# Half transposes in row tiles: a two-sequence attention and mixture kernel

## The chip, the cores and the metric

One Trainium2 chip; the program runs on eight cores, two sequences each, and no core talks to another. The metric is the device time of the slowest core in microseconds.

## The reference

The input x is 16 sequences of 512 tokens of 128 numbers, float32. Four layers follow each other; each takes a layer norm of the stream and adds its result to the stream:

```
x = x + attn_a(layernorm(x))   # 16 heads of 64, causal softmax; returns its input + out @ Wo
x = x + ffn(layernorm(x))      # 8 experts of 128x128, top 2 by gate, dense products
x = x + attn_b(layernorm(x))   # 16 heads of 8, scores * exp(-alpha*|i-j|), softmax, @ Wo.T + bo
x = x + ffn(layernorm(x))
```

## The kernel before, in words

A core's two sequences are two lanes, l = 0 and 1. The kernel writes out one program per engine by hand; `run` lays the same list of slots over all of them: a head, 64 units of attention A and a tail with the experts, then a head, 64 units of attention B and a tail. Lane 1 runs OFFSET = 4 slots behind lane 0. Order between engines is by semaphores only, and each engine works through its own list in order.

A unit is one head and one tile of 128 queries. In attention A unit n is head n // 4, query tile i = n % 4, with 128 (i + 1) keys. At its slot n TensorE makes the scores in three products of float32r parts, `scores_a` (L1098), 64 rows of contraction; when both lanes are in A the two lanes' products alternate and lie in opposite halves of the rows (`both_a`). VectorE adds the mask and takes the maximum (L825), ScalarE takes the exponential with its row sum (L555), VectorE the reciprocal (L816), GpSimd scales (L419), and three slots later (LAG = 3) TensorE transposes the unit in blocks of 128x128 (`turn_a`, L1113) and ScalarE copies it out (L547). Every fourth slot a lane projects one more part c of queries or keys with `project_part` (L970 to L972, into bank O): ScalarE rounds it to float32r (`keep_part`, L526), VectorE subtracts to get the rest (`split_part`, L696); parts 0 and 1 belong to the head of A, parts 2 to 15 to the units. Every eighth slot a lane multiplies values by the probabilities of two heads (L1078).

In attention B sixteen heads of 8 numbers are taken four at a time (a quad). Queries and keys of a quad, split in high and low parts, are brought into four row groups of 32 by four DMAs (`stack`, L357, on SP's queue), and GpSimd pads them to one head (`pad_keys`, L409), so that the scores of one head are one product over 128 rows (L1181). VectorE multiplies by the decay and takes the maximum (L879), GpSimd shifts (L428), TensorE transposes in four blocks (L1192), and ScalarE takes the exponential on the way out of PSUM (L582). Every eight units a lane multiplies values by probabilities (L1156), every sixteen it turns a quad of results (L1164).

A lane has three PSUM banks R and one bank O. In both attentions scores and transposed blocks go round the three banks:

```
def scores_bank(l, n):
    return R[l][2 * n % len(R[l])]

def turned_bank(l, stage, m):
    return R[l][(2 * (m + LAG[stage]) + 1) % len(R[l])]
```

In the head of B, slot 6 makes queries and keys (L1044), slot 7 copies them and makes the values, slot 8 splits them on VectorE (L842, L844), and from slot 10 GpSimd pads the first four heads; the head has 12 slots.

Of the kernel before, what the change touches and what calls it, by code (L numbers as in the profile page):

```python
# [19 lines left out]
P = 128  # L20
# [6 lines left out]
A, B = 0, 1  # L27
# [21 lines left out]
K_SLOTS = QUAD  # L49
# [30 lines left out]
PAD_FIRST_AT = 10  # L80
PAD_AT = [11, 13, 15, 17]
STACK_AT = [0, 5, 7, 23]

HEAD_SLOTS = [8, PAD_FIRST_AT + 2]
# [15 lines left out]
def unit_b(n):  # L100

    quad, half, head, tile = n // (2 * GROUP), n // GROUP % 2, n // 2 % QUAD, n % 2
    return quad, head, 2 * half + tile


def hybrid_kernel(nc, x, wq_t, wk_t, wv, wo, bwq_t, bbq, bwk_t, bbk, bwv_t, bbv, bwo_t, bbo, alpha,
# [5 lines left out]
    with ctx:  # L112
# [22 lines left out]
        head_rows = sb("head_rows", [P, QUAD])  # L135
# [42 lines left out]
        parts = sbs("parts", [P, QUADS + 2, SEQ], f32r)  # L178
        q_hi, q_lo = [t[:, 0:2, :] for t in parts], [t[:, 2:4, :] for t in parts]
        x_hi, x_lo = [t[:, 4, :] for t in parts], [t[:, 5, :] for t in parts]  # L180
        q_stack, k_stack = [t[:, 0:QUADS, :] for t in parts], [t[:, QUADS:QUADS + 2, :] for t in parts]
        k_pad = sbs("k_pad", [P, K_SLOTS, SEQ], f32r)
        k_hi, k_lo = [t[:, 0:2, :] for t in k_pad], [t[:, 2:4, :] for t in k_pad]
# [18 lines left out]
        R = [[pb(f"R{l}{n}") for n in range(3)] for l in LANES]  # L202
# [29 lines left out]
        qa_psum, qa_ready, qa_split = sems("qa_psum"), sems("qa_ready"), sems("qa_split")  # L232
# [7 lines left out]
        stacked, k_padded = [[sem(f"stacked{l}{g}") for g in range(QUADS)] for l in LANES], sems("k_padded")  # L240
# [44 lines left out]
        def scores_bank(l, n):  # L285
            return R[l][2 * n % len(R[l])]

        def turned_bank(l, stage, m):
            return R[l][(2 * (m + LAG[stage]) + 1) % len(R[l])]

# [27 lines left out]
        def _(sp):  # L318
# [10 lines left out]
            sp.dma_start(head_rows[:, :], c_head).then_inc(l_const, 16)  # L329
# [15 lines left out]
            def stack(l, g):  # L345

                feats = slice(ROW * g, ROW * g + ROW)
                if g == 0:

                    sp.wait_ge(halves_ready[l], 2)  # L350
                if g >= 2:

                    sp.wait_ge(k_padded[l], QUAD * (g - 1))
                k_place = QUADS + g % 2
# [19 lines left out]
        def _(pool):  # L374
# [23 lines left out]
            def pad_keys(l, g, hh):  # L398

                if (g, hh) == (0, 0):  # L400
                    pool.wait_ge(l_const, 16 * 4)
                pool.wait_ge(stacked[l][g], REPS * 16)
                head = QUAD * g + hh
                if head >= K_SLOTS:

                    quad, place = (head - K_SLOTS) // QUAD, (head - K_SLOTS) % QUAD
                    pool.wait_ge(sb_done[l], 2 * GROUP * quad + GROUP + 2 * place + 2)
                hold(pool, pool_passed)
                nc.gpsimd.tensor_scalar(k_pad[l][:, head % K_SLOTS, :], k_stack[l][:, g % 2, :].bitcast(f32), head_rows[:, hh:hh + 1], 1.0,  # L409
                                        ALU.mult, ALU.mult).then_inc(k_padded[l], 1)  # L410
# [39 lines left out]
            def tail_a(l, k):  # L450
                if k == NORM_AT[A] + 1:
                    inverse_deviation(l, A, 1)

            def head_b(l, k):
# [5 lines left out]
                if k >= PAD_FIRST_AT:  # L460
                    pad_keys(l, 0, k - PAD_FIRST_AT)

            def full_step_b(l, n):
                step_b(l, n)

                if n < 2:
                    pad_keys(l, 0, n + 2)
# [848 lines left out]
```

## Time and profile before

| | us |
|---|---|
| median of three runs | 425.18 (425.15 to 426.43) |
| the profiled execution's own time | 425.79 |
| its span, slowest core | 423.8 (cores 420.7 to 423.8, clock 0.974 to 0.983) |
| head, 0 to 24 | 24 |
| attention A's units, 24 to 196 | 172 |
| tail of A with the experts, head of B, 196 to 256 | 60 |
| attention B's units, 256 to 383 | 127 |
| tail of B with the experts, 383 to 424 | 41 |

Busy shares of the span: TensorE's matmuls 90%, its weight loads 67%, ScalarE 63%, VectorE 59%, GpSimd 46%. The stretches are read off where the units' instructions begin and end. A matmul's record lasts longer than its place in the array, since consecutive ones overlap and their ends are modelled: distances from start to start tell more than lengths. A weight load's record (PEld) begins where the load begins. "issue" as releaser is a wait for nothing that the profile shows.

### The profile page before, as it was taken

Reading aid. Unit: us, or ns where it says so; the run is one execution under the profiler, and the core shown is the slowest. Engines: PE = TensorE matmul, PEld = TensorE weight load, DVE = VectorE, ACT = ScalarE, POOL = GpSimd, SP = SyncE. Lnnn points to the kernel's source line nnn. Section 1 sums busy time; section 2 is a strip of 40 time slices with the busy share of each in tenths; the row PEclk is TensorE's granted clock in tenths of the full one; section 3 lists DMA queues with packets and bytes.
Section 4 is the critical chain, followed back from the end, with each engine's and each line's share of the span. In section 5 each row is a group of like instructions: output and inputs, shape, how many; then the busy total and the mean of one; then the engine's idle time right before and its main releaser. Section 6 shows DMA issues by size and latency. Waiting matters only on the chain.

```text
span 423.8 us, 9034 instructions; the slowest of 8 cores (420.7 to 423.8 us)
## 1 busy us (share of the span) xinstructions
PE 383.0 (90%) x2868; PEld 283.0 (67%) x2868; DVE 248.0 (59%) x985; ACT 267.1 (63%) x692; POOL 196.2 (46%) x315
## 2 busy tenths in 40 slices
PE   1599998999999999999899757999999999996996
PEld 1466665566656655666788735887787877864885
DVE  1866744543554445430358776877686776834684
ACT  1368987988888888884036432676575675662364
POOL 1623433433343434441000339999799798640000
PEclk9999999999999999999999996999999999998699
DMA  7710000000000000000000028203000000000001
GB/s 168 208 39 2 0 2 2 1 2 0 2 2 1 3 2 0 2 1 2 2 0 2 1 57 183 61 23 79 2 3 2 1 3 1 2 2 2 1 2 50
DMA packets 10990, 9.68 MB, mean 23 GB/s; under 512 B 2336, under 2 KB 8384, under 8 KB 10944
## 3 DMA queue, kind: packets, MB, share of 16 engines
q1 hardware_dynamic: 9600, 8.25, 8.0%
q10 hardware_dynamic: 1344, 0.85, 0.8%
q8 instruction: 24, 0.39, 0.4%
q14 instruction: 22, 0.18, 0.1%
HBM read 4.38 MB, written 0.52 MB: 12 GB/s over the span
## 4 chain that ended last, share of the span: by engine, by line
PE 72%; DVE 7%; ACT 7%; issue 6%; POOL 5%; DMA 2%; SPq 0%; DVEq 0%; POOLq 0%; ACTq 0%
PE R L1192 13%; PE O L1078 9%; PE R L1181 7%; PE R L1113 7%; PE O L1156 7%; PE R L1098 7%; ACT units L555 4%; PE O L970 3%; PE O L1143 3%; PE O L972 2%; PE O L971 2%; POOL units L419 2%; DMA tokens<-in 2%; PE O L1008 2%; PE R L970 2%
## 5 line engine op out<-in xcount | busy, mean ns | idle before, releaser
L419 POOL TENSOR_SCALAR units<-units,inverse_sum 128x128 f32<-128x128 f32 (+3 forms) x128 | 67.8, 535 | 107.7 <-DVE inverse_sum L816 107.7
L825 DVE CUSTOM_DVE_ANT_0 units<-R,causal 128x128 f32<-128x128 f32 (+3 forms) x128 | 61.3, 480 | 82.0 <-issue 71.2
L582 ACT ACTIVATE probs_t<-R 128x512 f32<-128x512 f32 x128 | 75.5, 600 | 51.9 <-PE R L1192 46.4
L879 DVE CUSTOM_DVE_ANT_0 units<-R,decay 128x512 f32<-128x512 f32 x128 | 85.6, 691 | 34.8 <-issue 29.7
L428 POOL TENSOR_SCALAR units<-units,max_b 128x512 f32<-128x512 f32 x128 | 87.7, 703 | 16.0 <-DVE max_b L879 15.7
L1192 PE MATMUL R<-ident,units 128*128 128x128 f32 x512 | 77.7, 275 | 1.8 <-DVE max_b L879 1.4
L555 ACT ACTIVATE units<-units,neg_max 128x128 f32<-128x128 f32 (+3 forms) x128 | 72.9, 570 | 5.0 <-DVE neg_max L825 5.0
L1192 PEld LDWEIGHTS R<-ident,units 128*128 128x128 f32 x512 | 63.2, 142 | 12.6 <-issue 4.4
L1181 PE MATMUL R<-k_pad,parts 128*128 128x512 f32 x128 | 62.2, 493 | 4.3 <-POOL k_pad L409 4.3
L547 ACT ACTIVATE probs_t<-R 128x128 f32<-128x128 f32 (+3 forms) x128 | 55.7, 440 | 4.3 <-PE R L1113 4.3
L1113 PE MATMUL R<-ident,units 128*128 128x128 f32 x320 | 53.8, 288 | 4.8 <-POOL units L419 2.7
L1098 PE MATMUL R<-k_pad,parts 64*128 64x384 f32 (+3 forms) x384 | 49.6, 350 | 1.7 <-ACT probs_t L547 1.6
L1113 PEld LDWEIGHTS R<-ident,units 128*128 128x128 f32 x320 | 33.8, 141 | 23.5 <-issue 10.9
L1098 PEld LDWEIGHTS R<-k_pad,parts 64*128 64x128 f32 x384 | 30.8, 187 | 16.7 <-issue 13.5
L384 POOL TENSOR_TENSOR rstd<-var_eps,minus_half 128x4 f32<-128x4 f32 x8 | 8.2, 1027 | 68.0 <-DVE var_eps L710 68.0
L1078 PE MATMUL O<-probs_t,tokens 128*64 128x512 f32 (+3 forms) x256 | 38.0, 439 | 0.0
L1181 PEld LDWEIGHTS R<-k_pad,parts 128*128 128x128 f32 x128 | 24.8, 197 | 10.7 <-issue 9.8
L1156 PE MATMUL O<-probs_t,heads_a 128*32 128x256 f32 x512 | 30.9, 382 | 0.0
L1078 PEld LDWEIGHTS O<-probs_t,tokens 128*64 128x64 f32 x256 | 17.0, 136 | 19.6 <-issue 16.7
L555 ACT ACTIVATION_READ_ACCUMULATOR units<-units,neg_max 128x1 f32 x128 | 26.3, 205 | 0.0
L409 POOL TENSOR_SCALAR k_pad<-parts,head_rows 128x512 fp32r<-128x512 f32 x32 | 22.3, 700 | 6.3 <-DMA parts<-heads_a 6.3
L534 ACT ACTIVATE heads_a<-O 128x512 f32<-128x512 f32 x16 | 9.6, 599 | 20.7 <-PE O L1078 20.7
(135 smaller groups left out, 557.9 us busy)
## 6 DMA issues: line engine op xcount, KB each, us to landing
parts<-heads_a SPq DMA_DIRECT2D x32, 128.0 KB, 2.4
heads_a<-in SPq DMA_DIRECT2D x2, 512.0 KB, 9.2
tokens<-in SPq DMA_DIRECT2D x2, 256.0 KB, 6.8
probs_t<-in ACTq DMA_DIRECT2D x2, 256.0 KB, 6.7
probs_t<-in SPq DMA_DIRECT2D x2, 256.0 KB, 9.4
wo_sb<-in SPq DMA_DIRECT2D x1, 512.0 KB, 10.6
out<-tokens SPq DMA_DIRECT2D x4, 128.0 KB, 1.9
decay<-in SPq DMA_DIRECT2D x1, 448.0 KB, 6.7
```

The costliest lines, as they stand in the source:

```text
L419: nc.gpsimd.tensor_scalar(probs_a[l][:, m % P_SLOTS[A], 0:cols], probs_a[l][:, m % P_SLOTS[A], 0:cols], inverse_sum[l][:, m:m + 1], 1.0, A ...
L428: nc.gpsimd.tensor_scalar(logits_b[l][:, m % P_SLOTS[B], :], logits_b[l][:, m % P_SLOTS[B], :], -1.0, max_b[l][:, m:m + 1], ALU.mult, ALU. ...
L555: nc.scalar.activation(probs_a[l][:, e % P_SLOTS[A], 0:cols], probs_a[l][:, e % P_SLOTS[A], 0:cols], ACT.Exp, scale=-1.0, bias=neg_max[l][ ...
L582: nc.scalar.activation(probs_tb[l][:, t // 2 % PT_SLOTS_B, :, P * (i % 2):P * (i % 2) + P], turned_bank(l, B, t)[:, :].rearrange("p (j q) ...
L825: nc.vector.tensor_tensor_reduce(out=probs_a[l][:, n % P_SLOTS[A], 0:cols], in0=scores_bank(l, n)[:, 0:cols], in1=causal[:, SEQ - cols:SEQ ...
L879: nc.vector.tensor_tensor_reduce(out=logits_b[l][:, e % P_SLOTS[B], :], in0=scores_bank(l, e)[:, :], in1=decay[:, first:first + SEQ], scal ...
L1078: mm = nc.tensor.matmul(O[l][DK * hh:DK * hh + DK, P * j:SEQ], v_a[l][:, j, DK * (h % V_HEADS):DK * (h % V_HEADS) + DK], probs_t[l][:, h % ...
L1098: mm = nc.tensor.matmul(scores_bank(l, n)[:, 0:cols], q[rows, slot, queries], k[rows, slot, 0:cols], start=(which == 0), stop=(which == 2))
L1113: mm = nc.tensor.transpose(turned_bank(l, A, m)[:, P * j:P * j + P], probs_a[l][:, m % P_SLOTS[A], P * j:P * j + P], ident[:, :])
L1156: mm = nc.tensor.matmul(O[l][ROW * hh:ROW * hh + ROW, HALF * half:HALF * half + HALF], v_b[l][:, j, QUAD * g + hh:QUAD * g + hh + 2, :].re ...
L1181: nc.tensor.matmul(scores_bank(l, n)[:, :], q_stack[l][:, g, P * i:P * i + P], k_pad[l][:, (QUAD * g + hh) % K_SLOTS, :], start=True, stop ...
L1192: mm = nc.tensor.transpose(turned_bank(l, B, m)[:, P * j:P * j + P], logits_b[l][:, m % P_SLOTS[B], P * j:P * j + P], ident[:, :])
```

## The change

The transposes of both attentions are made in halves of 64 rows: one half of a block's rows is a tile of the array of its own, takes 64 columns of the identity and writes a bank of its own. In A the halves alternate block by block (`turn_in_turn`), in B four of one tile and then four of the other (`turn_halves`), beginning with the tile that the unit's scores don't use. Scores of B become products over 64 rows: a head has 32 rows of data and 32 rows of zeros, so `pad_keys`, its mask and its constant go, the quad's rows are zeroed once (`zero_rows`), and `stack` issues 16 DMAs of 8 rows where it issued four of 32. The heads of a quad are taken in another order in lane 1 (`head_at`). A lane's banks are divided anew: in A two for scores, and one pair of banks in which both lanes' turned halves lie; in B one for scores and two for the halves of one unit. The waits follow from it. In A's units VectorE rounds the parts itself (`round_and_split_part`). The head of B has 10 slots, and the second, third and fourth quads are stacked at other slots.

```diff
-STACK_AT = [0, 5, 7, 23]
+STACK_AT = [0, 5, 18, 34]
-HEAD_SLOTS = [8, PAD_FIRST_AT + 2]
+HEAD_SLOTS = [8, 10]
...
+def head_at(l, place):
+    return place ^ l
...
+        scores_a_banks = [[R[0][0], R[1][1]], [R[1][0], R[1][2]]]
...
+        def scores_bank(l, stage, n):
+            return R[l][0] if stage == B else scores_a_banks[l][n % 2]
+        def turned_a(l, blocks):
+            return banks[0][:, 1:3, SEQ // 2 * l:SEQ // 2 * l + HALF_P * blocks]
+        def turned_b(l):
+            return banks[l][:, 1:3, 0:HALF_P * TILES]
+        def turned_before(l, stage, at):
+            return min(max(at - OFFSET * l - LAG[stage], 0), UNITS)
...
             def stack(l, g):
-                for r in range(REPS):
-                    rows, q_half, k_half = slice(ROW * r, ROW * r + ROW), r // 2, 2 + r % 2
-                    sp.dma_start(parts[l][rows, g:k_place + 1:k_place - g, :].bitcast(f32),
-                                 qk_parts[l][feats, q_half:k_half + 1:k_half - q_half, :]).then_inc(stacked[l][g], 16)
+                for hh in range(QUAD):
+                    feats = slice(ROW * g + HD * hh, ROW * g + HD * hh + HD)
+                    tile = 2 * (g % 2) + hh // 2
+                    for r in range(REPS):
+                        first, q_half, k_half = HALF_P * (hh % 2) + HD * r, r // 2, 2 + r % 2
+                        sp.dma_start(parts[l][first:first + HD, tile:tile + 7:6, :].bitcast(f32),
+                                     qk_parts[l][feats, q_half:k_half + 1:k_half - q_half, :]).then_inc(stacked[l][g], 16)
...
+            def zero_rows(l):
+                pool.wait_ge(sa_done[l], UNITS)
+                nc.gpsimd.memset(q_stack[l][:, :, :].bitcast(f32), 0.0).then_inc(rows_zeroed[l], 1)
...
+            def copy_turned(l, n, other):
                 t = n - LAG[A] - 1
                 if 0 <= t < UNITS:
                     act.wait_ge(ta_done[l], t + 1)
+                    if 0 <= other - LAG[A] - 1 < UNITS:
+                        act.wait_ge(ta_done[1 - l], other - LAG[A])
...
+            def both_a(n):
+                for l in LANES:
+                    copy_turned(l, n[l], n[1 - l])
+                for l in LANES:
+                    rest_a(l, n[l])
...
+            def round_and_split_part(l, c):
+                dve.wait_ge(qa_psum[l], c + 1)
+                nc.vector.tensor_copy(part_hi(l, c), part_bank(l, c)[:, :]).then_inc(part_rounded[l], 1)
+                dve.wait_ge(part_rounded[l], c - 1)
+                nc.vector.tensor_tensor(part_lo(l, c), part_bank(l, c)[:, :], part_hi(l, c).bitcast(f32), ALU.subtract).then_inc(qa_split[l], 1)
...
                 if n % TILES == 1 and n // TILES + 2 < HEADS_A:
-                    split_part(l, n // TILES + 2)
+                    round_and_split_part(l, n // TILES + 2)
...
             def scores_a(units):
-                    if n >= LAG[A] + 2:
-                        pe.wait_ge(pta_ready[l], n - LAG[A] - 1)
-                    elif n >= len(R[l]):
-                        pe.wait_ge(max_ready[l], n - len(R[l]) + 1)
+                    if n >= 2:
+                        pe.wait_ge(max_ready[l], n - 1)
...
+            def turn_halves(to, of, blocks, first):
+                for a, half in enumerate((first, 1 - first)):
+                    rows = slice(HALF_P * half, HALF_P * half + HALF_P)
+                    for j in range(blocks):
+                        mm = nc.tensor.transpose(to[:, half, HALF_P * j:HALF_P * j + HALF_P], of[rows, P * j:P * j + P], ident[rows, rows])
+            def turn_in_turn(to, of, blocks):
+                for j in range(blocks):
+                    for half in range(2):
...
+            def turn_a(n, lanes):
+                at = max(n[l] + OFFSET * l for l in lanes)
+                for l in LANES:
+                    if turned_before(l, A, at):
+                        pe.wait_ge(pta_ready[l], turned_before(l, A, at))
+                for l in lanes:
+                    m = n[l] - LAG[A]
+                    pe.wait_ge(norm_ready[l], m + 1)
+                    turn_in_turn(turned_a(l, i + 1), probs_a[l][:, m % P_SLOTS[A], :], i + 1).then_inc(ta_done[l], 1)
...
             def step_b(l, n):
                 if n < UNITS:
+                    g, place, i = unit_b(n)
+                    hh = head_at(l, place)
-                        pe.wait_ge(stacked[l][g], REPS * 16)
+                        pe.wait_ge(stacked[l][g], QUAD * REPS * 16)
-                    if n >= LAG[B] + 2:
-                        pe.wait_ge(ptb_ready[l], n - LAG[B] - 1)
+                    if n >= 1:
+                        pe.wait_ge(decayed[l], n)
+                    first = 1 - hh % 2
+                    rows, tile = slice(HALF_P * (hh % 2), HALF_P * (hh % 2) + HALF_P), 2 * (g % 2) + hh // 2
+                    nc.tensor.matmul(scores_bank(l, B, n), q_stack[l][rows, tile, P * i:P * i + P], k_stack[l][rows, tile, :],
                                      start=True, stop=True).then_inc(sb_done[l], 1)
                 m = n - LAG[B]
                 if 0 <= m < UNITS:
                     pe.wait_ge(shifted[l], m + 1)
+                    if m >= 1:
+                        pe.wait_ge(ptb_ready[l], m)
+                    turn_halves(turned_b(l), logits_b[l][:, m % P_SLOTS[B], :], TILES, first).then_inc(tb_done[l], 1)
```

## Rows read from the trace of the kernel before

**Rows 1.** Windows: busy us (x count) of each engine, clock, DMA share, GB/s.

```profile
24.00:196.00 172.00, 164.44 (x1119) 106.41 (x1119) 85.75 (x419) 144.91 (x442) 67.58 (x128) 0.99 0.01 2
```

**Rows 2.** Timeline, one period of A: start us, us, instruction, idle before.

```profile
108.00 2.37 PE L1078 MATMUL O<-probs_t,tokens 128*64 128x512 f32 x16
...
111.44 0.69 DVE L825 CUSTOM_DVE_ANT_0 units<-R,causal 128x512 f32<-128x512 f32 x1 [2.90 <-issue]
...
113.12 0.19 PEld L970 LDWEIGHTS O<-parts,wqk_hi 128*128 128x128 f32 x1
...
114.73 0.42 PEld L1098 LDWEIGHTS R<-k_pad,parts 64*128 64x128 f32 x6 [0.36 <-issue]
...
115.87 0.69 DVE L696 TENSOR_TENSOR k_pad<-O,k_pad 128x512 fp32r<-128x512 f32 x1
...
117.57 0.42 PEld L1113 LDWEIGHTS R<-ident,units 128*128 128x128 f32 x4 [0.35 <-POOL units L419]
...
118.16 0.20 PEld L1078 LDWEIGHTS O<-probs_t,tokens 128*64 128x64 f32 x4 [0.17 <-issue]
```

**Rows 3.** Timeline of the units of B; last, their row of the page.

```profile
256.97 0.08 DVE L879 DVE_READ_ACCUMULATOR2_ANT max_b<- 128x1 f32 x1
...
257.11 0.29 PEld L1181 LDWEIGHTS R<-k_pad,parts 128*128 128x128 f32 x1 [0.80 <-DVE max_b L879]
...
264.72 5.43 POOL L428 TENSOR_SCALAR units<-units,max_b 128x512 f32<-128x512 f32 x8
...
267.04 0.19 PEld L1181 LDWEIGHTS R<-k_pad,parts 128*128 128x128 f32 x1
...
267.67 0.08 DVE L879 DVE_READ_ACCUMULATOR2_ANT max_b<- 128x1 f32 x1
...
267.73 0.69 DVE L879 CUSTOM_DVE_ANT_0 units<-R,decay 128x512 f32<-128x512 f32 x1
...
L582 ACT ACTIVATE probs_t<-R 128x512 f32<-128x512 f32 x128 | 75.5, 600 | 51.9 <-PE R L1192 46.4
```

**Rows 4.** Chain that ended last: products of B, five double periods apart.

```profile
280.36 1.86 PE O L1156 x32
...
357.31 1.86 PE O L1156 x32
```

**Rows 5.** Timeline of a change of shape and a burst of transposes in A.

```profile
93.22 0.28 PE L1098 MATMUL R<-k_pad,parts 64*128 64x256 f32 x2
...
93.43 0.20 PEld L1113 LDWEIGHTS R<-ident,units 128*128 128x128 f32 x2
...
93.43 0.44 PE L1113 MATMUL R<-ident,units 128*128 128x128 f32 x2
```

**Rows 6.** Groups by line: busy us, mean ns, idle before.

```profile
L842 DVE CAST heads_a<-probs_t 128x512 fp32r<-128x512 f32 x4 | 1.7, 417 | 0.0
```

**Rows 7.** Timeline of SP's queue; last, issues with KB each and us to landing.

```profile
15.86 1.44 SPq L337 DMA_DIRECT2D be_sb<-in  x4
...
17.74 0.43 SPq L339 DMA_DIRECT2D bk_sb<-in  x1
...
251.35 1.24 SPq L357 DMA_DIRECT2D parts<-heads_a  x2
...
parts<-heads_a SPq DMA_DIRECT2D x32, 128.0 KB, 2.4
```

**Rows 8.** Timeline of the head of B; last, a row of windows.

```profile
248.31 1.10 PE L1044 MATMUL R<-probs_t,bq_sb 128*128 128x512 f32 x2 [0.78 <-ACT probs_t L503]
...
249.92 0.75 SPq L357 DMA_DIRECT2D parts<-heads_a  x1
...
251.92 0.69 DVE L844 TENSOR_TENSOR heads_a<-probs_t,heads_a 128x512 fp32r<-128x512 f32 x1
...
261.04 0.78 PE L1181 MATMUL R<-k_pad,parts 128*128 128x512 f32 x1
...
255.40:262.20 6.80, 5.59 (x16) 3.82 (x17) 4.04 (x12) 1.20 (x2) 6.14 (x10) 0.50 0.79 179
```

More of the change, by code:

```diff
@@ L48 @@
 PT_SLOTS_B = 5
-K_SLOTS = QUAD
 V_ROW = ROW // 2
@@ L100, in unit_b @@
 def unit_b(n):
-    quad, half, head, tile = n // (2 * GROUP), n // GROUP % 2, n // 2 % QUAD, n % 2
-    return quad, head, 2 * half + tile
+    quad, half, place, tile = n // (2 * GROUP), n // GROUP % 2, n // 2 % QUAD, n % 2
+    return quad, place, 2 * half + tile
+def head_at(l, place):
+    return place ^ l
 def hybrid_kernel(nc, x, wq_t, wk_t, wv, wo, bwq_t, bbq, bwk_t, bbk, bwv_t, bbv, bwo_t, bbo, alpha,
@@ L198, in hybrid_kernel @@
         heads_b = [t.rearrange("p i (h d) -> p i h d", d=HD) for t in normed]
-        R = [[pb(f"R{l}{n}") for n in range(3)] for l in LANES]
+        banks = [ctx.enter_context(nc.psum_tensor(f"R{l}", [P, 3, SEQ], f32)) for l in LANES]
+        R = [[t[:, n, :] for n in range(3)] for t in banks]
+        scores_a_banks = [[R[0][0], R[1][1]], [R[1][0], R[1][2]]]
         O = [pb(f"O{l}") for l in LANES]
@@ L661, in tail_b @@
                 mixture(l, B, k)
-            run(head_a, step_a, tail_a, head_b, step_b, tail_b)
+            run(head_a, step_a, tail_a, head_b, step_b, tail_b, both_a)
         @block.vector
@@ L1097, in scores_a @@
                         q, k = (q_lo if which == 2 else q_hi)[l], (k_lo if which == 1 else k_hi)[l]
-                        mm = nc.tensor.matmul(scores_bank(l, n)[:, 0:cols], q[rows, slot, queries], k[rows, slot, 0:cols], start=(which == 0), stop=(which == 2))
+                        mm = nc.tensor.matmul(scores_bank(l, A, n)[:, 0:cols], q[rows, slot, queries], k[rows, slot, 0:cols], start=(which == 0), stop=(which == 2))
                         if which == 2:
                             mm.then_inc(sa_done[l], 1)
-            def turn_a(l, n):
-                m = n - LAG[A]
-                if 0 <= m < UNITS:
+            def turn_halves(to, of, blocks, first):
[3 more added lines that the diff above has]
+                        mm = nc.tensor.transpose(to[:, half, HALF_P * j:HALF_P * j + HALF_P], of[rows, P * j:P * j + P], ident[rows, rows])
+                return mm
@@ new lines, in turn_in_turn @@
+            def turn_in_turn(to, of, blocks):
+                for j in range(blocks):
+                    for half in range(2):
+                        rows = slice(HALF_P * half, HALF_P * half + HALF_P)
+                        mm = nc.tensor.transpose(to[:, half, HALF_P * j:HALF_P * j + HALF_P], of[rows, P * j:P * j + P], ident[rows, rows])
+                return mm
+            def turn_a(n, lanes):
[5 more added lines that the diff above has]
+                    m = n[l] - LAG[A]
```

120 lines of the change are left out of this document (39 added, 81 removed).

## The prediction

> **What bounds the kernel now.** I read the page's busy shares and slices, then the windows, then the chain of waits, and for each of the two attentions the timeline of one repeating period. In attention A ScalarE is busy 144.9 of 172 us and TensorE's records cover 164.4 [rows 1], but a covered engine is not a full one, so the chain of a period must be walked. The probability-value products (16 matmuls of L1078) mark a period: they come every four steps of two units, sixteen periods in all.
>
> One such period, 108.0 to 118.2, closes as a chain [rows 2]. Products from 108.00, scores of 512 columns (L1098) behind them; VectorE starts their maxima at 111.44, takes lane 0's, then lane 1's reciprocal, GpSimd scales lane 1's probabilities, TensorE transposes them and starts the projection at 113.12; the projection runs to the next scores at 114.73; VectorE takes lane 0's maximum, then at 115.87 the split of lane 0's query or key part (L696, 0.69 us), then lane 1's reciprocal; GpSimd scales 512 columns; TensorE's four transposes of lane 1 start at 117.57 and the next products at 118.16. ScalarE's rounding of the parts (L526) is not on it: it is over before VectorE comes to the split. So TensorE waits inside the period (the row at 117.57 waited for GpSimd), and what VectorE does between 114.73 and 116.6 lengthens the period one for one.
>
> In attention B a unit takes 0.67 us: eight of GpSimd's shifts of logits (L428, 0.70 each, one per unit) take 5.43 us, and it is itself full at that pace, while TensorE's scores and four transposes just fit beside it [rows 3]. The products of two half quads (L1156, 1.86 us each) and one turn of a quad come per 16 units; from 280.36 to 357.31 that is five times 15.4 us [rows 4].
>
> **Attention A, the halves.** Two things get cheaper. First the transposes. In a burst the second matmul starts 0.11 us after the first (0.44 for two, one of them 0.33 long with its first load exposed), but the second weight load starts only 0.06 us after the first (0.20 for two that last 0.14 each) [rows 5]. So a transpose is set by streaming 128 columns of the identity, 0.109 us, and its load needs 0.056. Half the rows need 64 columns, 0.055 us. That row tiles run side by side the scores show: six loads of 64 rows in 0.42 us with 0.19 each is three pairs 0.11 us apart [rows 2]. A block of two halves is then about 0.058 us against 0.109; 20 blocks per period, 1.0 us. Second, the turn between shapes. The last score matmul pair (record 0.28) began at 93.22, its 256 columns stream in 0.11, and the next load, of 128 rows, began at 93.43; inside one shape the next load begins with the matmul, so each change of shape costs about 0.2 us [rows 5]. Scores and halves now have one shape: of 32 changes in four periods 12 go, 0.6 us a period. If TensorE's work set the period this would be 1.6 us of it.
>
> A rule of the Trainium skill speaks against the halves. TensorE: Matmul & The Clock Gate, section LDWEIGHTS, says that a load's time follows its columns and not its rows, 128 columns at 1.2 GHz. By it a half's load costs 0.107 us, as a whole's would; the trace's 0.06 us between two loads of whole blocks is half of that figure, and I go by the trace. The same page's reorder window would let both tiles load at once, so a block would cost 0.11 and the first saving would be 0 in place of 1.0.
>
> It is not TensorE's work that sets the period. Walking the same chain with the change: products to first maxima, the same; turn of lane 1 to projection, two blocks cheaper by 0.1 but now a change of shape, +0.15; projection to scores, the same; then VectorE rounds lane 0's part itself before its split. The trace has no such copy from PSUM. The bounds are VectorE's cast from SBUF, 0.42, and the two-operand split from PSUM, 0.69 [rows 2, 6]; I take 0.6, nearest to the one that reads PSUM. Four blocks of lane 1 before the products: -0.15. Sum +0.6 us, bounds +0.4 and +0.7. The second round (lane 1's) falls under the products. Fourteen periods carry parts: +8.4 (5.6 to 9.8); in the last three or four no part is projected, TensorE's saving shows, -1.2 to -1.5. The lone pair of banks for both lanes' transposed blocks makes TensorE wait for ScalarE's copies of the step before; two copies of 512 columns are 1.2 us by L582's 0.60 [rows 3]; they lie beside the stretches of the chain from scores to transposes (1.7 us to 113.12, 2.8 to 117.57) and cost nothing while ScalarE, two roundings a period lighter, keeps up. **A: +7 us (3 to 9).**
>
> **Attention B, the units.** TensorE gets far cheaper: the load (0.11), four halves of the other tile beside the stream of 512 columns (0.21) and four more halves, about 0.5 us a unit at most. But there is one scores bank a lane now: scores n wait for VectorE's read of n-1. The loop of a lane: load of the scores at 267.04 to the start of VectorE's row at 267.73, 0.69; that row to the end of its accumulator read, 0.62 + 0.08 = 0.70; from there to the load that waited for it 0.06 (256.97 + 0.08 to 257.11) [rows 3]. 1.45 us for one unit of each of two lanes, 0.72 a unit against 0.67. The one turned bank gives a second loop: load to last half 0.5, drain 0.2, ScalarE's 0.60, two semaphores 0.1: 1.4, just under it; if it were the longer, 1.55, 0.775 a unit. Between products, 16 x 0.05 = +0.8. The products then cost less, since a loop has slack: before, 15.4 - 16 x 0.67 = 4.7 for two and the quad; now about 1.85 each and 0.4, 4.1. Net +0.2 per 16 units, eight times, about +2, bounds -2 (loop at VectorE's 0.62, GpSimd's 0.67 binding) and +7 (0.775). The 32 paddings of keys go (GpSimd, 0.70 each), off the path. **B units: +3 us (-2 to +7).**
>
> **Head of B, the stacking.** This is the large term. A quad of a lane was four DMAs of 32 rows; it is sixteen of 8 rows. SP needs 0.64 us from one to the next (two in 1.24, the last 0.60) [rows 7]. The nearest small one, 8 rows of 512 B, comes every 0.36 us (four in 1.44). Mine have 2 KB rows in two planes as the large; I scale the large by the small's share (0.30 of 0.43 for 128 rows) and take 0.44, bounds 0.33 and 0.64. Landing takes 2.4. Lane 0: issue starts at 249.92 [rows 8]; 249.92 + 0.15 + 15 x 0.44 + 2.4 = 259.1 (257.4 to 262.1) for its first scores, before 255.4 (the stretch that the last of rows 8 begins with).
>
> Then lane 1. The head is two slots shorter (10 for 12), so when TensorE stands at lane 0's first unit, lane 1 is at slot 6 of its head: its query and key products (L1044) now lie behind that wait on TensorE's queue, where before they ran at 248.31. From there to the end of the fourth split was 4.3 us (252.61) [rows 8]. The granted clock was 0.50 from 255.40 after TensorE had stood idle since 251.2 [rows 8]; it will be there again, which makes four matmuls of 0.43 twice as long, and lane 0's first two decays stand between: 6 to 8 us, I take 7.5. Then 0.15 + 15 x 0.44 + 2.4 + 0.1 = 9.2 again. Lane 1's first scores: 259.1 + 7.5 + 9.2 = 275.8, before 261.0 [rows 8]. Lane 0 is at unit 4 in both, so all the rest of B moves by 14.8 (10 to 21); plus 1 for a restart at 1.2 GHz after the longer idle. Later quads: SP is done with both second quads some 22 us (at 0.64) after lane 1's start and the first is wanted at 18, at 0.44 it lands at 6; nothing. Zeroing the rows lies in the tail of A, where GpSimd has next to nothing to do, long before the stacking. **Head: +16 us (11 to 22).**
>
> The sum against the profiled execution's own time, 425.8 (span 423.8 and 2.0 around it, 0.6 above the median): 425.8 + 7 + 3 + 16 = 451.8, against the median 451. I say 450.
>
> **Rivals.** (1) TensorE's work does set the periods of A: its records cover 96% of A [rows 1]. Then 16 periods give back 1.6 us each, 26, and the whole is 425.8 + 16 + 3 - 26 = 419, faster. It decides from a saving in A of 19 us on. Against it: the closed chain. (2) Small DMAs issue at 0.33: the head costs 11 and the time is 445. (3) Halves in one tile load 0.11 apart, as the scores' loads do [rows 2], and B issues four of one tile in a row, so eight take 0.88 in place of 0.46; the turned loop becomes 1.85 us, 0.92 a unit, 128 x 0.2 = +26: 476. This is what the rule of the skill's TensorE page, named above, would do here. (4) The chain of A has slack that I missed and the round is hidden: 444.
>
> **How the numbers follow.** The main case 0.5, (1) 0.17, (2) 0.13, (3) 0.06, (4) 0.14. (1) with the cheaper DMAs gives 414. The range 434 to 467 holds the main case with its bounds, (2) and (4). 0.3% is about what a measurement of this kernel can tell from no change. Faster 0.17, within it 0.04 (rival 1 halfway), slower 0.79.
>
> **What would show it.** Right: sixteen L357-like issues back to back before B, TensorE idle for some 8 us twice (before lane 0's first scores and before lane 1's), periods of A at 11 us where parts are projected, transposes of lane 1 waiting for GpSimd there, weight loads of B's scores 1.44 us apart within a lane, released by VectorE. Wrong: A's periods at 9 us; the second idle missing or under 5 us; halves 0.1 us apart within one tile; a copy of VectorE well under 0.4 us.

## The result, and the profile after

The changed kernel takes 489.43 us (median of 4 runs, 486.77 to 490.69) against 425.43: ratio 1.149, 95% interval 1.144 to 1.154. Forecast were 450 and a range of 434 to 467: the sign is right, the size is not; 64 us were lost where 25 were forecast. The profiled execution has a span of 485.0 us, 61.2 more than before, where the terms of the forecast sum to 26. In some executions the cores of one die show a lower clock and the time is longer; the ratios below leave those out, so the medians of e5 and e11, with two of four such, stand above what their ratios say.

First the page: the span, the busy shares, the granted clock in 40 slices, and the groups of the scores of B, of the halves in B and A, of ScalarE's copies in A, and the issues.

```profile
span 485.0 us, 10744 instructions; the slowest of 8 cores (471.7 to 485.0 us)
PE 384.7 (79%) x3700; PEld 284.1 (59%) x3700; DVE 267.2 (55%) x1013; ACT 258.5 (53%) x664; POOL 178.3 (37%) x285
PEclk9988999988999989878999956558999999998599
L1220 PE MATMUL R<-parts 64*128 64x512 f32 x128 | 65.9, 540 | 37.4 <-DMA parts<-heads_a 26.0
L1123 PEld LDWEIGHTS R<-ident,units 64*128 64x128 f32 x1024 | 69.4, 147 | 3.8 <-issue 3.3
L1131 PE MATMUL R<-ident,units 64*128 64x64 f32 x640 | 40.6, 239 | 31.0 <-POOL units L423 17.4
L542 ACT ACTIVATE probs_t<-R 128x128 f32<-128x128 f32 (+3 forms) x128 | 49.2, 433 | 27.1 <-PE R L1131 27.0
parts<-heads_a SPq DMA_DIRECT2D x128, 32.0 KB
```

Two things are new. The granted clock falls again and again to half (1.2 of 2.4 GHz), in the middle of A too, in all for 103 us of this core's span against 22 before. And TensorE waits 26.0 us for the stacked rows. I cut the slowest core's span at marks that both traces have (first score load of A, first row of its fifteenth burst of products, first stacking DMA, first and last decay of B):

```
stage                          before (core 2)   after (core 1)   change   forecast
A: first scores to 15th burst      176.0             204.1         +28.1      +7
to first stacking DMA               49.3              49.0          -0.3       0
that DMA to first decay of B         6.4              14.6          +8.1      +3.7
first to last decay of B           121.0             144.1         +23.1     +15 (lane 1 +11, units +3, restart +1)
tail                                46.4              48.3          +1.9       0
```

One turn of A after, the counterpart of [rows 2], from its timeline (start us, us, instruction, [idle before and who ended it]):

```profile
101.40 0.42 PEld L1114 LDWEIGHTS R<-parts 64*128 64x128 f32 x6 [0.36 <-issue]
101.76 0.50 PEld L1131 LDWEIGHTS R<-ident,units 64*128 64x128 f32 x12
102.17 0.48 PEld L1114 LDWEIGHTS R<-parts 64*128 64x128 f32 x6
102.55 0.69 DVE L709 CAST parts<-O 128x512 fp32r<-128x512 f32 x1
103.27 0.69 DVE L711 TENSOR_TENSOR parts<-O,parts 128x512 fp32r<-128x512 f32 x1
103.44 0.36 PEld L1131 LDWEIGHTS R<-ident,units 64*128 64x128 f32 x8 [0.78 <-ACT probs_t L542]
103.95 0.41 DVE L840 CUSTOM_DVE_ANT_0 units<-R,causal 128x256 f32<-128x256 f32 x1
104.98 0.48 PEld L1131 LDWEIGHTS R<-ident,units 64*128 64x128 f32 x8 [1.18 <-POOL units L423]
105.58 1.12 PE L1093 MATMUL O<-probs_t,tokens 128*64 128x512 f32 x2
```

The mechanism is the one foreseen: the round (L709, 0.69, and 0.72 to the split) stands behind lane 0's scores, and lane 1's halves then wait for GpSimd (1.18). The halves are as cheap as forecast too: twelve weight loads, six blocks, in 0.50 us, the two loads of a block at once and the next two 0.06 us behind them, and no idle time between them and the scores on either side.

The head of B after, the counterpart of [rows 8]: issues, scores and decays from its timeline.

```profile
278.00 11.78 SPq L370 DMA_DIRECT2D parts<-heads_a  x16
291.61 0.76 PE L1220 MATMUL R<-parts 64*128 64x512 f32 x1 [16.07 <-DMA parts<-heads_a]
292.55 0.69 DVE L894 CUSTOM_DVE_ANT_0 units<-R,decay 128x512 f32<-128x512 f32 x1 [14.05 <-issue]
300.06 13.79 SPq L370 DMA_DIRECT2D parts<-heads_a  x19
313.51 0.79 PE L1220 MATMUL R<-parts 64*128 64x512 f32 x2 [9.91 <-DMA parts<-heads_a]
```

Both idle stretches of TensorE are there, 16.07 and 9.91 us where some 8 each were foreseen: sixteen DMAs need 11.78 us, 0.73 from one to the next, where I had 0.44. Lane 1's first scores come 21.9 us behind lane 0's (291.6, 313.5), before 5.6 (255.4, 261.04) [rows 8]: 16.3 of B's 23.1.

### The profile page after: what moved, and what is told of

Read it like the earlier page. It is cut to its first block and busy times, and to the rows that moved or that the text cites. A ratio compares the mean times of both kernels' runs of the same rounds, so it can differ in the third digit from the quotient of the medians.

```text
span 485.0 us, 10744 instructions; the slowest of 8 cores (471.7 to 485.0 us)
## 1 busy us (share of the span) xinstructions
PE 384.7 (79%) x3700; PEld 284.1 (59%) x3700; DVE 267.2 (55%) x1013; ACT 258.5 (53%) x664; POOL 178.3 (37%) x285
## 5 line engine op out<-in xcount | busy, mean ns | idle before, releaser
L1220 PE MATMUL R<-parts 64*128 64x512 f32 x128 | 65.9, 540 | 37.4 <-DMA parts<-heads_a 26.0
L1123 PE MATMUL R<-ident,units 64*128 64x64 f32 x1024 | 81.9, 236 | 1.5 <-ACT probs_t L590 1.5
L1123 PEld LDWEIGHTS R<-ident,units 64*128 64x128 f32 x1024 | 69.4, 147 | 3.8 <-issue 3.3
L1131 PE MATMUL R<-ident,units 64*128 64x64 f32 x640 | 40.6, 239 | 31.0 <-POOL units L423 17.4
L542 ACT ACTIVATE probs_t<-R 128x128 f32<-128x128 f32 (+3 forms) x128 | 49.2, 433 | 27.1 <-PE R L1131 27.0
L1131 PEld LDWEIGHTS R<-ident,units 64*128 64x128 f32 x640 | 31.4, 145 | 43.9 <-POOL units L423 20.6
L1220 PEld LDWEIGHTS R<-parts 64*128 64x128 f32 x128 | 25.2, 199 | 53.3 <-issue 34.8
L1114 PE MATMUL R<-parts 64*128 64x384 f32 (+3 forms) x384 | 49.8, 351 | 1.4 <-DVE neg_max L840 1.3
L1093 PE MATMUL O<-probs_t,tokens 128*64 128x512 f32 (+3 forms) x256 | 50.0, 544 | 0.8 <-issue 0.7
L1114 PEld LDWEIGHTS R<-parts 64*128 64x128 f32 x384 | 31.6, 191 | 12.9 <-issue 9.4
L1093 PEld LDWEIGHTS O<-probs_t,tokens 128*64 128x64 f32 x256 | 21.2, 166 | 27.2 <-issue 24.0
L1192 PE MATMUL O<-probs_t,heads_a 128*32 128x256 f32 x512 | 33.6, 407 | 0.0
L1192 PEld LDWEIGHTS O<-probs_t,heads_a 128*32 128x32 f32 x512 | 15.9, 117 | 11.2 <-issue 2.8
## 6 DMA issues: line engine op xcount, KB each, us to landing
wo_sb<-in SPq DMA_DIRECT2D x1, 512.0 KB, 12.5
```

The lines of the kernel that those rows point to most:

```text
L1093: mm = nc.tensor.matmul(O[l][DK * hh:DK * hh + DK, P * j:SEQ], v_a[l][:, j, DK * (h % V_HEADS):DK * (h % V_HEADS) + DK], probs_t[l][:, h % ...
L1114: mm = nc.tensor.matmul(scores_bank(l, A, n)[:, 0:cols], q[rows, slot, queries], k[rows, slot, 0:cols], start=(which == 0), stop=(which == 2))
L1123: mm = nc.tensor.transpose(to[:, half, HALF_P * j:HALF_P * j + HALF_P], of[rows, P * j:P * j + P], ident[rows, rows])
L1131: mm = nc.tensor.transpose(to[:, half, HALF_P * j:HALF_P * j + HALF_P], of[rows, P * j:P * j + P], ident[rows, rows])
L1192: mm = nc.tensor.matmul(O[l][ROW * hh:ROW * hh + ROW, HALF * half:HALF * half + HALF], v_b[l][:, j, QUAD * g + hh:QUAD * g + hh + 2, :].re ...
L1220: nc.tensor.matmul(scores_bank(l, B, n), q_stack[l][rows, tile, P * i:P * i + P], k_stack[l][rows, tile, :], start=True, stop=True).then_i ...
```

## The experiments

**What does VectorE's rounding cost alone?** e1 is the kernel before with only this edit; e2 is the changed kernel without it.

```
e1   scalar: -  if n % TILES == 1 ...: keep_part(l, n // TILES + 2)
     vector: -  split_part(l, n // TILES + 2)
             +  round_and_split_part(l, n // TILES + 2)
e2   the same lines turned round, in the changed kernel
```

> The kernel before, with VectorE's rounding of the twelve later parts of each lane as the only change; ScalarE no longer rounds them. If the rounding lies on the chain that sets A's period (theory 1, as in the prediction), each of 14 periods grows by what the cast takes beyond what ScalarE's round cost, so 425.4 becomes 431 to 436. If it is covered by other work (rival), the time stays within 1.5 us of 425.4. If freeing ScalarE is worth more than VectorE pays, it falls below 424.

> The changed kernel, with ScalarE rounding the parts as before. If VectorE's rounding (0.69 us, 28 times in the changed kernel, one lane's behind the other's) is a third of A's 28 us, this gives 479 to 482 against 489.4. If A's loss comes from elsewhere (half transposes, shared turned banks, the clock), it stays at 487 to 491. If longer idle stretches of TensorE are what brings the half clock, and the rounding makes them, it falls to 465 to 475.

e1: 439.34, ratio 1.031 (1.029 to 1.033), +13.7. e2: 466.54, ratio 1.095 (1.093 to 1.097), 22.9 below the changed kernel. So one edit costs 13.7 beside whole transposes and 22.9 beside halves: it is on the chain, and the halves make something of it dearer. e2 landed in the branch that puts this down to the clock. e1 lies above its expectation (which speaks of twelve parts a lane; the edit takes all fourteen). Its products of A show why: in the core before, the first burst comes 27.4 us after the first scores and the fifteenth 148.6 us later; in e1 33.0 and 155.9. That is +5.6 ahead of the first burst and +7.3 behind it. The distances between bursts split the 7.3 (sums in us of the ten periods that carry rounds and of the last four, which carry none; a dash where half clock falls into them):

```
                        ten periods    last four
before (core 2)            109.5          39.2
e1 (core 4)                116.8          39.2
e2 (core 4)                108.0            -
e3 (core 5)                115.9          42.7
e4 (core 5)                116.6          41.0
after (core 0)               -            40.7
```

So a period with rounds costs 0.73 more in e1, and there are ten such, not fourteen: of the 28 rounds of both lanes seven lie ahead of the first burst, twenty in these ten periods, and the last costs nothing. The prediction had no price for the first seven. Of their 5.6 us some 1.4 are half clock: this core of e1 has 6.8 us of it there, the core before 3.4, and e1's cores with 3.4 reach the first burst after 31.5 to 31.7. Ahead of that burst VectorE is asked for both lanes' parts close together (timeline of e1):

```profile
35.35 0.69 DVE L699 CAST k_pad<-O 128x512 fp32r<-128x512 f32 x1
36.07 0.69 DVE L701 TENSOR_TENSOR k_pad<-O,k_pad 128x512 fp32r<-128x512 f32 x1
36.68 0.41 DVE L830 CUSTOM_DVE_ANT_0 units<-R,causal 128x256 f32<-128x256 f32 x1
37.02 0.69 DVE L699 CAST parts<-O 128x512 fp32r<-128x512 f32 x1
37.74 0.69 DVE L701 TENSOR_TENSOR parts<-O,parts 128x512 fp32r<-128x512 f32 x1
38.70 0.37 POOL L419 TENSOR_SCALAR units<-units,inverse_sum 128x128 f32<-128x128 f32 x1 [5.98 <-DVE inverse_sum L821]
39.13 0.33 PE L1118 MATMUL R<-ident,units 128*128 128x128 f32 x1 [1.62 <-POOL units L419]
```

No burst of products lies under lane 1's round here; both rounds stand ahead of the reciprocal for which GpSimd and then TensorE wait. e9 asks whether it is these first parts:

```
e9   vector: (round_and_split_part if n // TILES + 2 < 6 else split_part)(l, n // TILES + 2)
     scalar: keep_part only from part 6 on
```

> The kernel before, with VectorE rounding only the first four of the fourteen later parts of each lane; ScalarE rounds the other ten as before. In the kernel where VectorE rounds all fourteen, the first products come 5.6 us later relative to the first scores, and each of the 14 periods that follow takes 0.52 us more. If that reading is right, this kernel costs 5.6 plus about 0.5 us: 431.0 to 432.5. If the cost is one and the same for every part, it is 4/14 of 13.7: 429.0 to 430.0.

431.54, ratio 1.016 (1.014 to 1.018): +6.4 for 4 of the 14 parts, in the range of the reading (431.0 to 432.5) and above the 3.9 of an even share. Its trace puts 4.8 of it into A (slowest core, as much half clock as before): 4.5 ahead of the first burst and 0.3 behind it.

**Do halves let the clock fall, or the waits for the shared turned banks?** e3 turns whole blocks in A (lane 0 in one of the two banks, lane 1 in the other), e4 also drops the waits for the other lane, e5 keeps halves and does each twice.

```
e3   -  for half in range(2): ... transpose(to[:, half, HALF_P * j: ...], of[rows, ...], ident[rows, rows])
     +  transpose(to[:, P * j:P * j + P], of[:, P * j:P * j + P], ident[:, :])
e4   -  act.wait_ge(ta_done[1 - l], ...)      and pta_ready of the other lane on TensorE
e5   +  turn_in_turn(...)                      ahead of the one that signals
```

> The changed kernel with whole 128-row transposes in attention A; lane 0 turns into one of the two banks and lane 1 into the other, and all waits stay as they are. If half transposes are what lets TensorE's granted clock fall so often in A (rival), the half-clock stretches of A shrink from about 41 us to about 7 and the time falls by 12 to 18 us, to 471 to 477. If the shared waits or the rounding make the loss (theories 1 and 2), the time stays within 4 us of 489.4.

> As the kernel beside it (whole transposes in A), and each lane's turn waits only for its own lane's copy and ScalarE's copy only for its own lane's turn, which separate banks allow. If the shared turned banks cost A about 8 us (theory 2), this is 6 to 10 us below the kernel beside it. If those waits only fill time in which something else is late, it is within 2 us of it.

> The changed kernel, with every half transpose of attention A done twice (the same blocks into the same places, signalled after the second time): TensorE's columns and rows at work per unit are then those of whole transposes, in the form of halves. Nothing is gained by it but work. If it is the work that halves save which lets the granted clock fall (theory), the half-clock stretches of A shrink from 41 us to under 10 and the time falls, to 473 to 480, though TensorE does more. If it is the form (64-row tiles) that the clock follows, they stay at about 41 us and the time rises by the added work that lies on the chain, to 492 to 500.

e3: 475.55 (1.117, 1.115 to 1.119), 13.9 less, as expected if halves let the clock fall. e4: 473.40 (1.111, 1.110 to 1.113), only 2.2 less than e3, 1.7 of it in the last four periods: the waits for the shared banks (theory 2 of the expectations) are out as a main cause, at least with whole blocks. e5: 1.123 (1.121 to 1.125), about 478.1 by its ratio: TensorE turns every block twice and the kernel gets about 11 us faster. The windows of A, each on the core named (length, busy us and count of TensorE and of its loads, then the others; PEclk is the third last column). The changed kernel, core 0 (its A begins 1.1 us behind this window's start and is as long), then core 1:

```profile
22.30:214.80 192.50, 156.67 (x1473) 106.79 (x1473) 105.38 (x448) 138.09 (x419) 70.76 (x130) 0.96 0.01 2
24.90:229.00 204.10, 168.94 (x1477) 112.98 (x1477) 104.42 (x446) 137.99 (x417) 70.78 (x130) 0.90 0.01 2
```

e5, core 0, whole A:

```profile
25.10:220.30 195.20, 171.51 (x2119) 125.54 (x2118) 104.57 (x446) 137.84 (x417) 70.74 (x130) 0.98 0.01 2
```

The first two rows are one program in one execution, 11.6 us apart. The cores differ in how long A ran at half clock, 13.7 us and 41.0. Taking that for every core from its own clock records gives this table (core with least, core with most half clock; A as in the stage table):

```
                                      A us, at half      A us, at half
before                                174.8,  0.0        176.2,  3.4
e1 round alone                        187.4,  3.4        188.9,  6.8
after                                 192.5, 13.7        206.1, 44.4
e2 halves, no round                   178.7,  6.8        184.3, 20.5
e3 whole, round                       190.3,  3.4        192.0,  6.8
e5 halves twice, round                194.3,  3.4        195.6,  6.8
e14 halves twice, no round            185.1,  3.4        185.3,  3.5
```

Five kernels have the A of the changed one (it, e6, e7, e8, e13). A line through their 40 cores is A = 185.9 + 0.43 x (us at half), correlation 0.98. Through the 16 cores of e2 and e10 it is 175.7 + 0.41 x. The values at zero are read off the lines below their lowest cores (13.7 and 6.8 us at half). By them halves alone cost A 0.9 us over 174.8 at full clock, halves and round 11.1, and every microsecond at half clock 0.43 more. A line is only a correlation, but single periods say the same: the one that begins at the fifth burst takes 12.5 us on core 0, with none of it at half clock, and 13.9 on core 1, with 3.7 us of it. What brings the half clock is the work that halves take from TensorE, not their form: with whole blocks (e3) it is down to the 3.4 to 6.8 us of e1, and in e5, which keeps the form and gives back the work, it is too. Before, TensorE's records cover 164.4 of 172.0 us [rows 1]; with halves 156.7 of 192.5; in e5 171.5 of 195.2. The Trainium skill (TensorE: Matmul & The Clock Gate, A second HAM failure mode: psum-queue depth-cycling) tells of a kernel whose TensorE idles briefly between groups of matmuls, often enough that its clock goes back and forth between the two levels. The trace agrees: there are many waits in A after and no long one. Its waits from 30 to 215 us on core 1 (us in total, times, longest):

```profile
PEld R L1131 <- ACT probs_t L542: 19.5, 27, 1.4
PEld R L1131 <- POOL units L423: 19.2, 26, 1.2
PEld R L1114 <- issue: 8.8, 24, 1.3
```

e14 asks the same without the round.

```
e14  e2, and   +  turn_in_turn(...)            ahead of the one that signals
```

> The changed kernel with ScalarE rounding the parts as before and each half transpose of attention A done twice. Beside the same kernel with single halves (466.5; A takes 184.3 us, 20.5 of them at half clock). If halves cost A only through the clock, the half clock falls under 7 us and A takes 177 to 180: 459 to 462. If the doubled work lies on the chain, or the halves' shared banks and waits cost time themselves, it stays at 465 or more.

467.69 (1.100, 1.098 to 1.102), no gain over e2: the branch in which the doubled work lies on the chain. The clock came back (half clock 20.5 to 3.4 us), the time did not: A is 185.2. By the slope 17.1 us at full clock are worth 7.0, so the second set of halves costs as much and 0.9 more. Filler for the clock pays only where more is lost at half clock than it takes.

**The head of B.** e6 puts lane 1's products ahead of lane 0's wait, e7 halves what one queue issues, e13 works through the wait that e6 leaves.

```
e6   -  HEAD_SLOTS = [8, 10]
     +  HEAD_SLOTS = [8, 12]
e7   sync:    for r in (0, 2) if g == 0 else range(REPS):
     scalar:  at slot 9 of head_b, the DMAs with r in (1, 3) by act.dma_start
e13  e6, and at unit 0 of lane 0, ahead of its wait for stacked:
     +  for _ in range(12): matmul(R[0][2], bq_sb, x_plain_b[0])
```

> The changed kernel with attention B's units two slots later in each lane's order, so that TensorE has lane 1's query, key and value products ahead of its wait for lane 0's stacked rows. Theory: lane 1's DMAs then follow lane 0's directly in the queue, and its first scores come at about 303 instead of 313.5; less what is queued ahead, the time falls by 7 to 11 us, to 478 to 482. Rival: lane 1's DMAs only move the wait into lane 0's second quad, or the end is set by lane 0, and the time stays at 487 to 490.

> The changed kernel with half of the first quad's 16 DMAs of each lane issued from ScalarE's queue and half from SyncE's. If the price of the stack is what an issue takes on its queue (0.73 us apart, 16 of them), 11.8 us become about 6 in each lane and the time falls by 9 to 12 us, to 477 to 481. If the transfers themselves share something that sets 0.73 us each, both queues issue at 1.46 us apart and the time stays at 487 to 490.

> The kernel with B's units two slots later, and 12 products of 512 columns (0.93 us each at full clock) into an unused bank ahead of TensorE's wait for lane 0's stacked rows; nothing uses their results, and they fill a wait of 12.4 us. If the idle wait brings the half clock that runs from 8 us ahead of B's first decay to 26 us behind it (theory), that stretch shrinks or goes, B's first 32 decays take 30 to 33 us instead of 37.7, and the time falls by 4 to 8 us, to 470 to 474. If the first units bring it themselves, by their waits for the single scores bank, it starts anew at the first units and the time stays within 2 us of 477.7.

e6: 477.69 (1.123, 1.119 to 1.126), -11.7; first to last decay of B 134.3 us in place of 144.1: the order of the lanes cost 9.8. e7: 482.07 (1.132, 1.127 to 1.138), -7.4. Its queues:

```profile
279.22 7.15 ACTq L521 DMA_DIRECT2D parts<-heads_a  x8
279.23 33.21 SPq L370 DMA_DIRECT2D parts<-heads_a  x27
298.02 7.36 ACTq L521 DMA_DIRECT2D parts<-heads_a  x8
```

Eight issues in 7.15 us: two queues side by side are slower each (0.89 us an issue) but share the sixteen, and first DMA to first decay falls from 14.6 to 11.1. The issue on its queue is the price, mostly. The gain stays under the 9 to 12 expected, and part of the reason is what stands behind lane 1's issues on ScalarE: its exponential for lane 0 starts only when they are over, and TensorE waits for it.

```profile
305.43 0.60 ACT L602 ACTIVATE probs_t<-R 128x512 f32<-128x512 f32 x1 [10.88 <-issue]
306.17 0.70 PE L1137 MATMUL R<-ident,units 64*128 64x64 f32 x8 [5.34 <-ACT probs_t L602]
```

e13: 478.06 (1.123, 1.118 to 1.127), nothing gained; the theory of the idle wait falls. The same stretch ahead of B's first decay, e6 on core 6:

```profile
280.10:294.40 14.30, 1.77 (x10) 1.10 (x8) 2.40 (x5) 0.73 (x2) 0.00 (x0) 0.72 0.28 41
```

and e13 on core 4:

```profile
279.10:293.30 14.20, 12.89 (x34) 5.74 (x32) 2.60 (x6) 0.92 (x2) 0.00 (x0) 0.94 0.28 41
```

The work held the clock through the wait, and 0.7 us after the first decay it fell all the same, for 27 us (e6: until 26 us after it). B's first 32 decays took 38.8 us beside 37.7. So B's start brings it, and not the wait ahead of it; that lane 0 alone, each score waiting for VectorE, and then both lanes' starts give TensorE too little work is my reading, which no run varied.

**B's units.** e8 takes the halves out of B but leaves the 64-row scores, with two banks for them.

```
e8   -  turn_halves(turned_b(l), ...)         two half banks, one scores bank
     +  four whole transposes into R[l][2], scores in R[l][n % 2], wait decayed n - 1
```

> The changed kernel with whole 128-row transposes into one bank in attention B, and its scores in two banks in turn. Scores still have 64 rows and are stacked by 128 DMAs. If the loop over the single scores bank sets B's units (0.72 us each of a lane, theory), the 16 units of a lane's quad take 15.2 to 15.4 instead of 15.6 us and the time falls by 1 to 2 us. If TensorE's halves were what kept them at 15.6, whole transposes add TensorE time and it rises by up to 7 us. Either way under 8 us: B's loss lies in its head.

528.22 (1.242, 1.238 to 1.247), 38.8 above the changed kernel. Both theories of the expectation missed. The timeline of e8, TensorE's matmuls and then its loads:

```profile
360.45 0.50 PE L1218 MATMUL R<-parts 64*128 64x512 f32 x1
360.88 0.66 PE L1121 MATMUL R<-ident,units 128*128 128x128 f32 x4
361.47 0.50 PE L1218 MATMUL R<-parts 64*128 64x512 f32 x1
361.90 0.66 PE L1121 MATMUL R<-ident,units 128*128 128x128 f32 x4
...
360.88 0.42 PEld L1121 LDWEIGHTS R<-ident,units 128*128 128x128 f32 x4 [0.25 <-issue]
361.47 0.18 PEld L1218 LDWEIGHTS R<-parts 64*128 64x128 f32 x1 [0.17 <-issue]
```

A unit takes 1.02 us where it took 0.67 before [rows 3]: each turn from 64 rows to 128 and back leaves 0.25 and 0.17 us in front of the load. The first could be a wait for GpSimd, to which the profile puts down 44 of the 64 turns to 128 rows between 340 and 420 us, but the 20 that wait for nothing are as long (us in total, times, longest):

```profile
PEld R L1121 <- POOL units L432: 10.7, 44, 0.2
PEld R L1121 <- issue: 4.9, 20, 0.2
```

128 units of 0.35 us more are 45 us; B took 62.8 more than before, 16.3 of it lane 1's late start, which e8 keeps. The Trainium skill (TensorEngine Tiling (Array Packing), Key Properties) says that a change of tiling mode, not of the tile alone, drains TensorE; the trace agrees, at about 0.2 us each way. In attention B scores of 64 rows are paid for only if the transposes have 64 too.

**Together.** e10 mends the round, the lane order and the queues; e11 also has whole transposes with own waits in A.

```
e10  e2 + e6 + e7            e11  e10 + e4
```

> The changed kernel with three parts mended together: ScalarE rounds the parts, B's units come two slots later, and half of each lane's first 16 DMAs go by ScalarE's queue. Alone they gave 22.9, 11.7 and 7.3 us. If they are independent causes of the loss, this is 444 to 451; what is left over the kernel before is then the half transposes in A (8.3 us by the stage times) and the rest of B's head and units. If two of them are one cause seen twice, it is 455 or more.

> As the kernel beside it, and whole transposes in attention A, each lane with its own turned bank and its own waits. Of the change only attention B's 64-row scores, their 128 DMAs and B's half transposes are left. If halves cost A 8 us through the granted clock even without VectorE's rounding, this is 7 to 9 us below the kernel beside it, about 438 to 442, and A's half-clock stretches are under 7 us in all. If halves save A time once the rounding is gone, it is above it.

e10: 456.05 (1.072, 1.068 to 1.075), 5 above the range for independent causes and in the one for parts that overlap. A gave its share (182.8 on the slowest core) and first to last decay of B is 132.8, but first DMA to first decay is 14.4 us again. The timeline of e10:

```profile
256.90 7.27 ACTq L521 DMA_DIRECT2D parts<-heads_a  x8
264.22 0.60 ACT L498 ACTIVATE probs_t<-O 128x512 f32<-128x512 f32 x1 [9.91 <-issue]
264.96 2.04 PE L1075 MATMUL R<-probs_t,bq_sb 128*128 128x512 f32 x2 [9.77 <-ACT probs_t L498]
270.35 0.79 PE L1236 MATMUL R<-parts 64*128 64x512 f32 x1
```

ScalarE's copy of lane 1's input stands behind its eight issues, lane 1's products behind the copy, and lane 0's first scores behind those, as e6 orders them. So what the second queue gave ahead of the first decay is lost when lane 1's work comes first; the tail takes 2.5 us more too (50.8), with more half clock. e11: 1.052 (1.049 to 1.056), about 447, above the expected 438 to 442; below e10 by the 9 that were expected, since e10 itself came out high. On its core 3 A takes 177.2 us with none of it at half clock. So 2.4 of A's 28 are left, and B with its head keeps the rest.

**Half clock in the kernel before.** If half clock costs 0.4 us each, the kernel before has some to give back.

```
e12  before, +  4 matmuls of 512 columns ahead of lane 0's wait for stacked rows in B
             +  3 ahead of the wait of turn_heads_b of lane 1
```

> The kernel before, with 4 products of 512 columns into an unused bank ahead of TensorE's wait for lane 0's stacked rows in B, and 3 ahead of its wait for lane 1's last head in the tail; their results are used by nothing. In the kernel before, two half-clock stretches follow these two idle stretches (255.4 to 262.2, 388.5 to 398.7). If TensorE's idle time is what brings them, they shrink and the time falls by 2 to 5 us, to 421 to 424, below both kernels. If they come anyway, the time stays at 425.4 or rises by under 1 us.

423.97, ratio 0.9982 (0.9970 to 0.9994): the interval lies under 1, but the gain of 0.8 us is under the 0.3% that I count, and 2 to 5 were expected. Half clock fell from 21.6 to 10.2 us of the span, the tail from 46.4 to 44.9. The stretch after the last decay, first the kernel before on core 2, 21.2 us from 377.40:

```profile
377.40:398.60 21.20, 17.57 (x135) 13.90 (x136) 10.29 (x48) 6.05 (x11) 3.42 (x4) 0.76 0.00 1
```

and e12 on core 0:

```profile
378.80:400.00 21.20, 19.08 (x148) 13.50 (x149) 10.66 (x50) 7.52 (x15) 3.42 (x4) 0.92 0.01 1
```

## Why the prediction was wrong

- **A, the round (+7).** The chain was read rightly: the round is on it. The size failed in "fourteen periods carry parts" and in the 0.6: ten periods carry them, at 0.73 each (e1), above the upper bound of 0.7, and seven of the 28 rounds lie ahead of the first burst of products, where both lanes' rounds count: 5.6 us, 4.2 without its half clock (e9 shows 4.5 there). That 14 x 0.6 less 1.2 is 7.2 and the periods of e1 gave 7.3 is chance. With halves the round comes to 10.2 at full clock (185.9 - 175.7).
- **A, the last periods (-1.2 to -1.5).** "TensorE's saving shows" failed: at full clock the last four take 40.7 us for 39.2 before, with whole blocks 42.7 (e3), with whole blocks and own waits 41.0 (e4). So the new banks, waits and order of copies cost there what the halves save, and more; which of them costs the last 1.8 of e4 is open. The halves do give 1.5 us, in the ten periods before (e2, 108.0 for 109.5), where the terms of the forecast cancelled.
- **A, no term for the clock.** The largest miss. The prediction took 1.6 us a period of work from TensorE and added waits, and left the granted clock at the level that it had found. By the slope, 37.6 us more at half clock are 16.2 of A's 28.1. The saving of work on TensorE is real, but next to nothing of it reaches A's time (0.9 us over before at full clock, e2 and e10), and it was this saving that brought the half clock. The two edits are dear together: e1 keeps the clock (3.4 to 6.8 us at half), e2 loses up to 20.5, both 44.4.
- **Copies' waits "cost nothing".** 19.5 us of them are in A after, but e4 gives back only 2.2. Near enough, though shown with whole blocks only; halves with banks of their own weren't tried.
- **Head of B, the issue (0.44 taken, 0.64 the upper bound).** It was 0.73: the scaling from the 512-byte row was wrong, and so was the bound, for a DMA of 8 rows took longer to issue than one of 32 [rows 7]. 16 x 0.29 is 4.6 us in each of the two waits, which is lane 0's +8.1 for +3.7, and most of lane 1's +16.3 for +11. That lane 1's products would lie behind lane 0's wait was right, and the order is most of lane 1's loss (e6 gives 9.8 back).
- **B, the units and the restart.** 16 units take 15.5 to 15.6 us for 15.4, as forecast. From lane 1's first scores to the last decay 6.8 us were lost for 3 + 1: 2.3 of it behind the first 32 decays, the other 4.5 in them, for the most part at half clock, which the idle wait does not bring (e13).
- **The rivals.** (1) a faster A: the saving exists, but the chain sets the time, and 1.5 us of it in ten periods are all that reach it. (3) halves of one tile 0.11 apart in B: at full clock they are 0.06 apart. (2) and (4) pointed the wrong way. No rival said that what is saved on TensorE can lower its clock.

Sum of what was missed: in A 16.2 by the clock and 4.9 by rounds and last periods, 9.7 ahead of lane 1's first scores (9.2 of it issues), 2.8 from there to the last decay, 1.9 in a tail with its own half clock, less 0.3: 35.2, which is the 61.2 found less the 26 forecast for the span.

## What to carry over

A saving on an engine that is nearly full but not what sets the pace is not worth nothing: it can be worth less than nothing, when that engine's clock follows its work, as it did here. Before lightening TensorE, price the half clock from the rows and read several cores, for they are a free experiment. And count a DMA by its issues on its queue, with whatever stands behind them; here the smaller one was no cheaper.

## What was not expected of the hardware

- Cores of one execution of one program spend from 13.7 to 44.4 us of A at half clock, and A's time follows at 0.43 us for each.
- Doing each half transpose twice made the kernel about 11 us faster (e5), and gained nothing without the rounding (e14, 467.7 for e2's 466.5).
- An SBUF-to-SBUF DMA of 8 rows and 32 KB takes 0.69 us to issue and 0.73 to the next, one of 32 rows and 128 KB 0.60 and 0.64 [rows 7]; on two queues at once an issue takes 0.89 (e7).
- VectorE's rounding cast from PSUM takes 0.69 us for 128x512, as long as its two-operand split, where the cast from SBUF took 0.42 [rows 6].
